# A sparse first mixture of experts in a graph network on one core: tokens go to slots of two experts, in place of eight dense experts

## The chip, the cores and the metric

The kernel runs on one core of a Trainium2 chip. The metric is the device time of one execution, in microseconds (us). Engines are named as the profile names them: PE is TensorE, DVE VectorE, ACT ScalarE, POOL GpSimd, and SP SyncE, which here only issues DMAs. Everything is computed in float32 where no other type is named.

## The reference

A graph network over 3125 nodes with 256 features, padded to 3200 rows, which are 25 blocks of 128. Four residual layers, each on a layer norm of x:

```
x = x + gnn0(layernorm(x), src, dst, edge attributes)      # equivariant convolution, 53125 edges
x = x + ffn0(layernorm(x))                                 # first mixture: 8 experts, top 2
x = x + gnn1(layernorm(x), edges)                          # three attention layers
x = x + ffn1(layernorm(x), edges)                          # second mixture: 4 experts, top 2
```

The first mixture, and the radial network of the first layer, which are what the change touches:

```
xn = (x - mu) * rsqrt(var + eps) * gamma + beta
logits = xn @ Wr + br                                      # 256 -> 8
top_vals, top_idx = top_k(logits, 2);  w = softmax(top_vals)
for e in range(8):                                         # W1 256x512, W2 512x256
    y += w_full[:, e] * (gelu(xn @ W1[e] + b1[e]) @ W2[e] + b2[e])

hid = silu(edge_length_embedded @ fc_w0 / sqrt(8))         # per edge: 8 -> 64
w = hid @ fc_w1 / sqrt(64)                                 # 64 -> 256, weights of the messages
```

Only two of a token's eight weights in w_full are not zero.

## The kernel before

The kernel is a sequence of stages. Each stage has its own program for each engine, and the engines meet at a barrier at the end of a stage. Within one, they hand work over by counting semaphores. Order: the inputs are loaded and the edges sorted by target (to about 700 us), the equivariant layer (to about 1725), the first mixture (to 2574), three attention layers, a second sort and a router, the second mixture (5855 to 6256), and the store.

Equivariant layer, stage eqe. It goes through 112 steps of four blocks of 128 edges. In a step PE turns the radial inputs of the four blocks (8 columns each, so a tile of 128x32) into attrT of 32x128 (L957), computes the hidden layer from it with two matmuls over 32 rows against fc0, in which the four blocks' weights stand on a diagonal (L950), computes the message weights (L983), and adds up messages by target with matmuls against 0/1 matrices (L970, L973). DVE multiplies messages and adds the sums into acc (L896), ACT scales the 0/1 matrices and copies, POOL gathers the sources' rows with indirect DMAs (L835).

First mixture. Stage moet: for each of the 25 blocks PE turns the normed rows and computes the eight logits. ACT keeps the turned rows in xnT. Stage gate: DVE ranks the eight logits of each token and makes gates, which are zero except for the first two ranks (L1092). Stage moeb: the gates times b2 are added into x. Stage moee: for each of the eight experts in turn, over all 3200 tokens, PE computes the hidden layer in 320 columns at a time with the weights stationary (L1223). ACT applies gelu with the bias (L1267), PE computes the second layer (L1238), and DVE adds gate times result into x (L1284). SP loads an expert's weights into one of two buffers (L1202, L1204) while the other expert runs. The second mixture runs through the same function with four experts, and the change leaves it as it is.

## Time and profile before

| what | before |
|---|---|
| time, median of 3 runs | 6273.4 us (6266.53 to 6281.11) |
| profiled execution: time, span | 6274.06 us, 6272.2 us |
| PE busy over the span | 4956.0 us, 79% |
| DVE, ACT, POOL busy | 3671.1, 1430.8, 2848.2 us |
| mean granted clock of PE | 0.794 |
| first mixture, logits to last sum into x | 1780 to 2573.6 us |

Busy shares are averages over stages with different limits. A granted clock of 1.00 is the 2.4 GHz level of TensorE, one of 0.50 the 1.2 GHz level.

### The profile page before, as it was taken

The page shows a single profiled execution, that of the slowest core. Times are in us where ns is not written, and L with a number is a line of the kernel's source. Part 1 is how long each engine was busy: PE and PEld are TensorE (multiplying, and loading weights), DVE is VectorE, ACT ScalarE, POOL GpSimd, SP SyncE. Part 2 cuts the span into 40 slices and gives each one's busy share as a digit, 9 for nine tenths or more (in the row PEclk, how much of TensorE's full clock was granted, in tenths as well). Part 3 has the DMA queues.
Part 4 walks back from the last instruction along what each step waited for, and adds up shares of the span by engine and source line. Part 5 has one row for each costly group of instructions (what it writes and reads, how often), then busy time and mean ns, then how long its engine had stood idle before and what let it go on. Part 6 is the DMA issues. An engine that isn't in the chain of part 4 may idle for free. (4 is left out here: it accounts for less than half of the span.)

```text
span 6272.2 us, 103491 instructions
## 1 busy us (share of the span) xinstructions
PE 4956.0 (79%) x24404; PEld 3671.3 (59%) x24405; DVE 3671.1 (59%) x12275; ACT 1430.8 (23%) x4657; POOL 2848.2 (45%) x2834
## 2 busy tenths in 40 slices
PE   6999589999949999657874787657783997466698
PEld 3666367777737777545553555435552565455477
DVE  7777557777651111367874777757778775345211
ACT  0333157777622222200001000000000232000221
POOL 1777235555200000177753777277770575676000
PEclk9999999999959999876776777767776555555699
DMA  2000122222200000144433444244440000111000
GB/s 70 6 6 6 36 63 72 72 72 73 39 15 7 13 13 7 56 125 118 125 78 104 119 126 119 52 133 116 125 108 7 1 1 4 43 35 14 14 14 20
DMA packets 177630, 349.36 MB, mean 56 GB/s; under 512 B 65854, under 2 KB 109684, under 8 KB 170612
## 3 DMA queue, kind: packets, MB, share of 16 engines
q0 software_dynamic: 118912, 244.83, 16.0%
q1 hardware_dynamic: 58484, 102.02, 4.6%
q8 instruction: 73, 1.20, 0.1%
q14 instruction: 161, 1.32, 0.1%
HBM read 322.00 MB, written 24.65 MB: 55 GB/s over the span
## 5 line engine op out<-in xcount | busy, mean ns | idle before, releaser
L1376 POOL DMA_INDIRECT att_ring<-gat_table,att_idx x1344 | 1409.8, 1049 | 1473.4 <-ACT att_idx L1385 1064.8
L1623 PE MATMUL att_sum_ps<-att_ring,att_pick 128*128 128x260 f32 x2688 | 998.8, 535 | 238.6 <-DVE att_ring L1510 234.2
L1623 PEld LDWEIGHTS att_sum_ps<-att_ring,att_pick 128*128 128x128 f32 x2688 | 678.3, 265 | 439.6 <-DVE gats_acc L1519 199.0
L1519 DVE TENSOR_TENSOR gats_acc<-gats_acc,att_sum_ps 128x260 f32 x1344 | 561.0, 417 | 116.5 <-PE att_sum_ps L1623 93.1
L835 POOL DMA_INDIRECT eqe_got<-table,eqe_idx x448 | 423.7, 946 | 397.3 <-ACT eqe_idx L911 285.8
L1510 DVE TENSOR_TENSOR att_ring<-att_ring 128x256 f32<-128x256 f32 x1344 | 558.1, 416 | 1.3
L918 ACT ACTIVATE eqe_spick<-eqe_pick,recs_rec 128x128 f32<-128x128 f32 x1792 | 546.2, 388 | 45.0 <-PE eqe_sum_ps L973 45.0
L1223 PE MATMUL moee_h_ps<-moe_xnT,moee_w 128*128 128x320 f32 x1920 | 531.4, 436 | 20.4 <-DMA moee_w<-in_L_ffn_W 15.5
L1238 PE MATMUL moee_y_ps<-moee_w,moee_h 128*128 128x256 f32 x2400 | 525.8, 379 | 0.0
L1238 PEld LDWEIGHTS moee_y_ps<-moee_w,moee_h 128*128 128x128 f32 x2400 | 456.0, 190 | 67.1
L540 POOL DMA_INDIRECT gnn_sorted<-sortg_rec_out,sortg_place_i x420 | 411.7, 980 | 147.7 <-issue 128.8
L1223 PEld LDWEIGHTS moee_h_ps<-moe_xnT,moee_w 128*128 128x128 f32 x1920 | 367.1, 192 | 174.4 <-issue 29.7
L1284 DVE SCALAR_TENSOR_TENSOR all_x<-moee_y_ps,moe_gates,all_x 128x256 f32<-128x256 f32 x200 | 96.7, 484 | 609.0 <-PE moee_y_ps L1238 609.0
L1267 ACT ACTIVATE moee_h<-moee_h_ps,moee_b 128x320 f32<-128x320 f32 x480 | 253.1, 527 | 754.2 <-PE moee_h_ps L1223 754.2
L1376 POOL DMA_INDIRECT attr_ring<-route_table,attr_idx x320 | 318.6, 996 | 170.6 <-issue 91.4
L1577 PE MATMUL att_d_ps<-gat_dst,att_od 128*128 x4032 | 345.4, 175 | 57.2 <-DVE att_od L1416 40.9
L896 DVE TENSOR_TENSOR eq_acc<-eq_acc,eqe_sum_ps 128x512 f32 x448 | 305.2, 681 | 138.1 <-PE eqe_sum_ps L973 137.8
L973 PEld LDWEIGHTS eqe_sum_ps<-eqe_msg,eqe_spick 128*128 128x128 f32 x2688 | 370.9, 192 | 23.2
L1577 PEld LDWEIGHTS att_d_ps<-gat_dst,att_od 128*128 128x128 bf16 x4032 | 282.2, 101 | 174.4 <-issue 97.9
L973 PE MATMUL eqe_sum_ps<-eqe_msg,eqe_spick 128*128 128x128 f32 x2688 | 372.5, 275 | 0.0
L492 PE MATMUL sortg_at_ps<-sortg_snap,sortg_blkT 26*128 26x128 f32 x840 | 332.3, 497 | 0.0
L540 POOL DMA_INDIRECT route_sorted<-sortr_rec_out,sortr_place_i x288 | 281.6, 978 | 106.5 <-issue 88.6
(513 smaller groups left out, 7619.5 us busy)
## 6 DMA issues: line engine op xcount, KB each, us to landing
att_od<-low_row SPq DMA_DIRECT2D x42, 1024.0 KB
att_ring<-gat_table,att_idx POOLq DMA_INDIRECT x1344, 2.9
moee_w<-in_L_ffn_W SPq DMA_DIRECT2D x24, 512.0 KB, 4.6
attr_od<-low_row SPq DMA_DIRECT2D x10, 1024.0 KB
gat_table<-gatn_row SPq DMA_DIRECT2D x75, 130.0 KB, 2.1
eqe_got<-table,eqe_idx POOLq DMA_INDIRECT x448, 2.7
gnn_sorted<-sortg_rec_out,sortg_place_i POOLq DMA_INDIRECT x420, 2.1
attr_ring<-route_table,attr_idx POOLq DMA_INDIRECT x320, 2.4
```

The costliest lines, as they stand in the source:

```text
L492: nc.tensor.matmul(at_ps[s % 2][:, q * P:(q + 1) * P], blkT[s % 2][0:H, q * P:(q + 1) * P], snap[s % 2][0:H, q * P:(q + 1) * P], start=Tru ...
L540: nc.gpsimd.indirect_dma_start(sorted_dram, bass.IndirectOffsetOnAxis(ap=place_i[s][:, q:q + 1], axis=0), rec_out[s][:, q * W:(q + 1) * W] ...
L835: nc.gpsimd.indirect_dma_start(got[s][:, t * D:(t + 1) * D], None, table[:, 0:D], bass.IndirectOffsetOnAxis(ap=idx[s][:, t:t + 1], axis=0) ...
L918: last = nc.scalar.activation(spick[(s + 1) % 2][:, (t * 4 + c) * P:(t * 4 + c + 1) * P], pick[(s + 1) % 2][:, t * P:(t + 1) * P], ACT.Cop ...
L973: mm = nc.tensor.matmul(o[:, 4 + c::3 - c], lhs[:, (c + 1) * P:(c + 2) * P], m[:, 4:6 + c:c + 1], start=False, stop=c == 2, skip_group_che ...
L1223: mm = nc.tensor.matmul(h_ps[c % 4][:, 0:half], w1_s[s][:, k * HID + m * P:k * HID + (m + 1) * P], xnT[:, k * NPAD + gr * NG + r * half:k ...
L1238: mm = nc.tensor.matmul(y_ps[c % 2][:, 0:D], h[v % 2][:, m * NG + j * P:m * NG + (j + 1) * P], w2_s[s][:, m * D:(m + 1) * D], start=m == 0 ...
L1376: nc.gpsimd.indirect_dma_start(ring[:, k * F:(k + 1) * F], None, table, bass.IndirectOffsetOnAxis(ap=idx[h][:, q * G + t:q * G + t + 1], a ...
L1510: return nc.vector.tensor_tensor(v, v, row[:, 4 * hd:].unsqueeze(2).to_broadcast([P, 4, hd]), ALU.mult)
L1519: nc.vector.tensor_tensor(dst, dst, sum_ps[t][:, 0:F], ALU.add).then_inc(added, 1)
L1577: mm = nc.tensor.matmul(d_ps[:, 0:P].rearrange("p (h t) -> p t h", h=4)[:, k], od[h][:, k * P:(k + 1) * P], dst3[:, ds(blks.of[k % 16] * 1 ...
L1623: nc.tensor.matmul(sum_ps[t][:, 0:F], pick[q % 2][:, t * P:(t + 1) * P], half[h][:, k], start=True, stop=True).then_inc(summed, 1)
```

## The change

The first mixture no longer computes every expert for every token. Each token's row is written into two slots, one for each of its experts, of an array xs in memory, in which every expert has a run of slots that starts at a multiple of 128. 57 tiles of 128 slots hold any distribution, (2 x 3200 + 8 x 127) / 128 rounded down. Each tile belongs to one expert. In detail:

- clear: at the start of the kernel DVE zeroes a 128x256 tile, and one DMA on ACT's queue writes it to all 57 tiles of xs. The wait for it stands before the scatter.
- moet: xnT is no longer kept. SP's queue gets, behind the router's weights, the loads of all eight experts' weights and of the biases, broadcast over 128 rows: 18 DMAs.
- slots: DVE works out from the ranks each token's two slots and weights, and each tile's expert; two matmuls count tokens.
- moes: POOL issues 50 indirect DMAs, which scatter xn into xs.
- moee: 57 tiles, written out one after the other. Per tile v SP loads 128 rows; PE turns them (turn), computes 128x512 with the rows stationary (first_layer), turns that in four pieces (turn_hidden), and computes the second layer (second_layer). PE's rounds hold these for tiles v+3, v+2, v+1 and v. DVE copies the turned rows, adds b1, and adds b2; ACT applies gelu; SP stores the result to ys. The tile's expert is read into a register, from which the weights are addressed, eight tiles at a time.
- moec: 50 indirect gathers from ys on POOL, and for each a multiply-add into x on DVE.
- eqe: fc0, the radial inputs and attrT have 128 rows in place of 32, the additional ones zero. L957 now turns a 128x128 tile, L950 works on 128 rows.
- b1 of the first mixture is no longer transposed on the host.

PE in the expert stage. Before, a stretch of one expert, where the hidden layer of one group of tokens goes over to the second layer of the group ahead of it (moee_h_ps and moee_y_ps are the two layers' results):

```order
L1223 MATMUL moee_h_ps<-moe_xnT,moee_w_0 128x320 x2
L1221 REGISTER_ALU
L1223 MATMUL moee_h_ps<-moe_xnT,moee_w_0 128x320 x2
L1236 ISA
L1238 MATMUL moee_y_ps<-moee_w_0,moee_h 128x256 x4
L1236 REGISTER_ALU
L1238 MATMUL moee_y_ps<-moee_w_0,moee_h 128x256 x4
```

Now, one round of PE (xT is the turned rows, pre the first layer before gelu, h the turned hidden layer):

```order
L1240 MATMUL moee_xT_ps<-all_ident,moee_rows 128x128 x2
L1250 ISA
L1250 MATMUL moee_pre_ps<-moe_w,moee_xT 128x512
L1250 ISA
L1250 MATMUL moee_pre_ps<-moe_w,moee_xT 128x512
L1259 MATMUL moee_h_ps<-all_ident,moee_pre 128x128 x4
L1267 REGISTER_ALU
L1267 MATMUL moee_y_ps<-moe_w,moee_h 128x256
L1267 ISA
L1267 MATMUL moee_y_ps<-moe_w,moee_h 128x256
```

Two more such second-layer matmuls close the round. Six transposes per tile are new, and the tokens are now the stationary side of the first layer.

SP in the expert stage. Before, an expert's weights, behind the wait for a free buffer:

```order
L1201 DMA moee_b_0<-in_L_ffn_b 128x4
L1202 ISA
L1202 DMA moee_w_0<-in_L_ffn_W 128x2x512
L1204 DMA moee_w_0<-in_L_ffn_W 128x4x256
```

Now, rows in and results out, in turns:

```order
L1218 DMA moee_rows<-xs 128x256 x5
L1225 DMA ys<-moee_y 128x256
L1218 DMA moee_rows<-xs 128x256
L1225 DMA ys<-moee_y 128x256
```

The weights' loads moved ahead to the logits stage. A load of rows now stands on the queue behind the store of the tile five before it.

POOL around the expert stage. Before there was nothing between the gating and the attention layers (gate_ramp is the gating's, att_ring the attention's):

```order
L1064 IOTA gate_ramp 128x8
L1061 UNCONDITIONAL_BRANCH
L179 ISA x5
L1366 UNCONDITIONAL_BRANCH
L1376 DMA att_ring<-gat_table,att_idx 128x260 x64
```

Now:

```order
L1082 IOTA slots_tile_f 1x64
L1079 UNCONDITIONAL_BRANCH
L179 ISA
L1189 UNCONDITIONAL_BRANCH
L1194 DMA xs<-ffn_xn,moe_slot 7296x256 x50
L1188 UNCONDITIONAL_BRANCH
L179 ISA x2
L1325 UNCONDITIONAL_BRANCH
L1330 DMA moec_got<-ys,moe_slot 128x256 x50
```

The 50 scatters stand in a stage ahead of the tiles, the 50 gathers in one behind them.

```diff
...
-            fc0 = M.sb("fc0", [G * 8, G * MUL])
+            fc0 = M.sb("fc0", [P, G * MUL])
-            attr = [M.sb(f"attr{s}", [P, G * 8]) for s in range(2)]
-            attrT = M.sb("attrT", [G * 8, P])
+            attrT = M.sb("attrT", [P, P])
...
+                    for t in attr:
+                        nc.gpsimd.memset(t[:, :], 0.0).then_inc(cleared, 1)
...
+                    act.wait_ge(cleared, 5)
...
-                            nc.scalar.activation(attr[s % 2][:, :].rearrange("p (t f) -> p t f", t=G),
+                            nc.scalar.activation(attr[s % 2][:, 0:G * 8].rearrange("p (t f) -> p t f", t=G),
...
-                            nc.scalar.activation(attrT[:, :], small_ps[0:G * 8, 0:P], ACT.Copy).then_inc(copied, 1)
+                            nc.scalar.activation(attrT[:, :], small_ps[:, 0:P], ACT.Copy).then_inc(copied, 1)
...
-                            nc.tensor.transpose(small_ps[0:G * 8, 0:P], attr[s % 2][:, :],
+                            nc.tensor.transpose(small_ps[:, 0:P], attr[s % 2][:, :],
...
+HID = 512
+SLOTS_0 = (2 * NPAD + 8 * (P - 1)) // P
+SLOT_GROUP = 8
...
+                nc.tensor.matmul(in_ps[:, 0:NB * n], C.upper[:, :], chosen[:, :], start=True, stop=True)
+                nc.tensor.matmul(of_ps[:, 0:NB * n], ones[:, :], chosen[:, :], start=True,
+                                 stop=True).then_inc(counted, 1)
+                nc.vector.tensor_scalar(chosen[:, :], rank[:, :], 1.5, None, ALU.is_lt).then_inc(marked, 1)
...
+                    link(nc.vector.tensor_scalar(first[:, :], rank[:, :], float(k), None, ALU.is_equal))
+                    link(nc.vector.tensor_tensor(prod[:, :], first[:, :], place[:, :], ALU.mult))
+                    link(nc.vector.tensor_reduce(sum_f[:, :], by_block(prod), AX.X, ALU.add))
+                    link(nc.vector.tensor_copy(slot[:, k * NB:(k + 1) * NB], sum_f[:, :]))
...
+                    loads(sp, weights_in, [(b1_s[:, :], broadcast_rows(a[b1].rearrange("e h -> (e h)"))),
+                                           (b2_s[:, :], broadcast_rows(a[b2].rearrange("e d -> (e d)")))])
+                    for e in range(n):
+                        loads(sp, weights_in, [
+                            (w1_s[:, e * KD * HID:(e + 1) * KD * HID].rearrange("p (k h) -> p k h", k=KD),
+                             a[w1][e:e + 1, :, :].rearrange("o (k p) h -> p (o k) h", p=P)),
+                            (w2_s[:, e * KH * D:(e + 1) * KH * D].rearrange("p (k d) -> p k d", k=KH),
+                             a[w2][e:e + 1, :, :].rearrange("o (k p) d -> p (o k) d", p=P))])
...
+        gating(nc, tag, logits, gates, n, rank)
+        expert_slots(nc, C, L, gates, rank, slot, weight, expert_of, n)
...
+                    pool.wait_ge(xs_cleared, 16)
+                    for b in range(NB):
+                        for k in range(2):
+                            nc.gpsimd.indirect_dma_start(
+                                xs, bass.IndirectOffsetOnAxis(ap=slot[:, k * NB + b:k * NB + b + 1], axis=0),
+                                xn[:, b * D:(b + 1) * D], None).then_inc(sent, 16)
+                    pool.wait_ge(sent, 16 * 2 * NB)
...
+                    def load(v):
+                        after(sp, turned, v - 3)
+                        sp.dma_start(rows[v % 4][:, :], xs[v * P:(v + 1) * P, :]).then_inc(came[v % 4], 16)
+                    for v in range(4):
+                        load(v)
+                    for v in range(T):
+                        if v + 4 < T:
+                            load(v + 4)
+                        sp.wait_ge(finished, v + 1)
+                        sp.dma_start(ys[v * P:(v + 1) * P, :], y[v % 3][:, :]).then_inc(stored[v % 3], 16)
+                    for s in range(3):
...
+                    def turn(v):
+                        pe.wait_ge(came[v % 4], v // 4 * 16 + 16)
+                        after(pe, copied, v - 1)
+                        for k in range(KD):
+                            mm = nc.tensor.transpose(xT_ps[v % 2][:, k * P:(k + 1) * P],
+                                                     rows[v % 4][:, k * P:(k + 1) * P], C.ident[:, :])
+                        mm.then_inc(turned, 1)
...
+                    def first_layer(v):
+                        if v % SLOT_GROUP == 0:
+                            experts[v // SLOT_GROUP % 2].load(v // SLOT_GROUP)
+                        pe.wait_ge(copied, v + 1)
+                        after(pe, biased, v - 1)
+                        for k in range(KD):
+                            mm = nc.tensor.matmul(pre_ps[v % 2][:, :], xT[v % 2][:, k * P:(k + 1) * P],
+                                                  w1_s[:, ds(expert(v) * (KD * HID) + k * HID, HID)],
+                                                  start=k == 0, stop=k == KD - 1)
+                        mm.then_inc(up, 1)
...
+                    def turn_hidden(v):
+                        for m in range(KH):
+                            mm = nc.tensor.transpose(h_ps[v % 2][:, m * P:(m + 1) * P],
+                                                     pre[v % 2][:, m * P:(m + 1) * P], C.ident[:, :])
+                        mm.then_inc(flipped, 1)
...
+                    def second_layer(v):
+                            mm = nc.tensor.matmul(y_ps[v % 2][:, 0:D], h[v % 2][:, m * P:(m + 1) * P],
+                                                  w2_s[:, ds(expert(v) * (KH * D) + m * D, D)],
+                                                  start=m == 0, stop=m == KH - 1)
+                        mm.then_inc(down, 1)
...
+                    pe.wait_ge(weights_in, 16 * (2 * n + 2))
+                    for v in range(-3, T):
+                        if v + 3 < T:
+                            turn(v + 3)
+                        if 0 <= v + 2 < T:
+                            first_layer(v + 2)
+                        if 0 <= v + 1 < T:
+                            turn_hidden(v + 1)
+                        if v >= 0:
+                            second_layer(v)
...
+                        nc.scalar.activation(h[v % 2][:, :], h_ps[v % 2][:, :], ACT.Gelu).then_inc(gelued, 1)
...
+                    for v in range(-3, T):
+                        if v + 3 < T:
+                            dve.wait_ge(turned, v + 4)
+                            nc.vector.tensor_copy(xT[(v + 3) % 2][:, :], xT_ps[(v + 3) % 2][:, 0:D]).then_inc(copied, 1)
+                        if 0 <= v + 2 < T:
...
+                            nc.vector.tensor_tensor(pre[(v + 2) % 2][:, :], pre_ps[(v + 2) % 2][:, :],
+                                                    b1_s[:, ds(expert(v + 2) * HID, HID)], ALU.add).then_inc(biased, 1)
...
+                            dve.wait_ge(down, v + 1)
+
+                            after(dve, stored[v % 3], v // 3 * 16)
+                            nc.vector.tensor_tensor(y[v % 3][:, :], y_ps[v % 2][:, 0:D],
+                                                    b2_s[:, ds(expert(v) * D, D)], ALU.add).then_inc(finished, 1)
...
+                    for v in range(2 * NB):
+                        after(pool, added, v - 7)
+                        b, k = v // 2, v % 2
+                        nc.gpsimd.indirect_dma_start(
+                            got[v % 8][:, :], None, ys,
+                            bass.IndirectOffsetOnAxis(ap=slot[:, k * NB + b:k * NB + b + 1], axis=0)
+                        ).then_inc(came[v % 8], 16)
...
+                        xb = x[:, b * D:(b + 1) * D]
+                        nc.vector.scalar_tensor_tensor(xb, got[v % 8][:, :], weight[:, k * NB + b:k * NB + b + 1], xb,
+                                                       ALU.mult, ALU.add).then_inc(added, 1)
...
+                nc.vector.memset(nothing[:, :], 0.0).then_inc(zeroed, 1)
+                act.dma_start(xs.rearrange("(t p) d -> p t d", p=P),
+                              nothing[:, :].unsqueeze(1).to_broadcast([P, SLOTS_0, D])).then_inc(cleared, 16)
...
+        xs = nc.dram_tensor("xs", [SLOTS_0 * P, D], F32).ap()
+        ys = nc.dram_tensor("ys", [SLOTS_0 * P, D], F32).ap()
+        nothing = S.sb("nothing", [P, D])
+        clear_slots(nc, xs, nothing, xs_cleared)
...
-                        experts(nc, C, "0", xn, x, 8, a, "L0_ffn_W1", "L0_ffn_b1", "L0_ffn_W2", "L0_ffn_b2",
-                                wr="L0_ffn_Wr", br="L0_ffn_br")
+                        sparse_experts(nc, C, "0", xn, x, 8, a, "L0_ffn_W1", "L0_ffn_b1", "L0_ffn_W2", "L0_ffn_b2",
+                                       "L0_ffn_Wr", "L0_ffn_br", xs, ys, xs_cleared)
...
```

## Rows read from the trace of the kernel before

**Rows 1.** Windows of the first mixture: window, us, busy by engine (instructions), PEclk, DMA, GB/s

```profile
1779.00:1815.00 36.00, 30.16 (x150) 29.50 (x150) 10.00 (x51) 17.55 (x50) 0.00 (x0) 0.50 0.01 1
1815.00:1829.00 14.00, 0.00 (x0) 0.00 (x0) 12.26 (x26) 1.65 (x2) 0.14 (x1) 0.50 0.00 0
1875.00:1881.00 6.00, 6.00 (x13) 3.88 (x14) 0.00 (x0) 2.08 (x3) 0.00 (x0) 0.55 0.34 114
1881.00:2564.00 683.00, 679.59 (x2829) 536.51 (x2828) 93.84 (x194) 171.54 (x321) 0.00 (x0) 1.00 0.03 9
```

**Rows 2.** Timeline, ends of the gating and experts: start, us, engine, line, idle before

```profile
1828.11 0.37 DVE L1092 TENSOR_TENSOR moe_gates<-moe_gates,gate_top 128x200 f32<-128x200 f32 x1
1829.37 0.30 SPq L1159 DMA_DIRECT2D moeb_b<-in_L_ffn_b  x1
2573.07 0.48 DVE L1284 SCALAR_TENSOR_TENSOR all_x<-moee_y_ps,moe_gates,all_x 128x256 f32<-128x256 f32 x1 [1.24 <-PE moee_y_ps L1238]
```

**Rows 3.** Timeline of PE in one step of the equivariant layer

```profile
1404.83 0.83 PE L973 MATMUL eqe_sum_ps<-eqe_msg,eqe_spick 128*128 128x128 f32 x6
1405.59 0.71 PE L950 MATMUL eqe_hid_ps<-eqe_attrT,eqe_fc 32*128 32x128 f32 x4
1406.22 0.28 PE L957 MATMUL eqe_small_ps<-all_ident,eqe_attr 128*32 128x128 f32 x1
1406.35 0.60 PE L970 MATMUL eqe_sum_ps<-eqe_msg,eqe_spick 128*128 128x256 f32 x2
1406.78 0.83 PE L973 MATMUL eqe_sum_ps<-eqe_msg,eqe_spick 128*128 128x128 f32 x6
1407.45 1.02 PE L983 MATMUL eqe_w_ps<-eqe_fc,eqe_hid 128*128 128x512 f32 x2
1408.31 0.59 PE L970 MATMUL eqe_sum_ps<-eqe_msg,eqe_spick 128*128 128x256 f32 x2
```

**Rows 4.** Windows of the equivariant layer's end and of the attention's node projection

```profile
1694.00:1714.00 20.00, 19.84 (x173) 18.52 (x173) 9.83 (x29) 18.10 (x56) 0.00 (x0) 1.00 0.00 0
2606.00:2634.00 28.00, 28.00 (x140) 22.24 (x138) 11.41 (x46) 15.57 (x44) 0.00 (x0) 0.97 0.31 105
```

**Rows 5.** Groups of PE in 2606 to 2634: count, busy us, mean ns, idle

```profile
L1685 PE MATMUL gatn_o_ps<-gatn_w,gatn_turned 128*128 128x264 f32 x94 | 26.4, 404 | 0.0
L123 PE MATMUL gatn_t_ps<-all_ident,gatn_block_in 128*128 128x128 f32 x46 | 9.0, 279 | 0.0
```

**Rows 6.** Groups of DVE and ACT, whole span

```profile
L1692 DVE COPY gatn_row<-gatn_o_ps 128x260 f32<-128x260 f32 x75 | 32.1, 429 | 61.8 <-PE gatn_o_ps L1685 61.8
L896 DVE TENSOR_TENSOR eq_acc<-eq_acc,eqe_sum_ps 128x512 f32 x448 | 305.2, 681 | 138.1 <-PE eqe_sum_ps L973 137.8
L1496 DVE TENSOR_TENSOR gats_acc<-gats_acc,att_f_ps 128x256 f32 x42 | 17.7, 420 | 101.3 <-issue 101.3
L1267 ACT ACTIVATE moee_h<-moee_h_ps,moee_b 128x320 f32<-128x320 f32 x480 | 253.1, 527 | 754.2 <-PE moee_h_ps L1223 754.2
```

**Rows 7.** DMA issues: count, KB each, median us from issue to landing

```profile
moee_w<-in_L_ffn_W SPq DMA_DIRECT2D x24, 512.0 KB, 4.6
gat_table<-gatn_row SPq DMA_DIRECT2D x75, 130.0 KB, 2.1
eqe_got<-table,eqe_idx POOLq DMA_INDIRECT x448, 2.7
gnn_sorted<-sortg_rec_out,sortg_place_i POOLq DMA_INDIRECT x420, 2.1
```

**Rows 8.** Groups of POOL's indirect DMAs, whole span

```profile
L540 POOL DMA_INDIRECT gnn_sorted<-sortg_rec_out,sortg_place_i x420 | 411.7, 980 | 147.7 <-issue 128.8 <-DVE sortg_place_i L449 18.9
L835 POOL DMA_INDIRECT eqe_got<-table,eqe_idx x448 | 423.7, 946 | 397.3 <-ACT eqe_idx L911 285.8 <-issue 111.6
```

**Rows 9.** Window of the first loads

```profile
4.00:24.00 20.00, 0.00 (x0) 0.00 (x0) 0.62 (x3) 0.00 (x0) 0.20 (x1) 1.00 0.98 351
```

**Rows 10.** Timeline, the sort's first instruction behind its loads

```profile
27.04 0.38 DVE L293 CAST sortg_key<-sortg_dst_i 128x420 f32<-128x420 int32 x1 [16.51 <-DMA sortg_rec<-in_gnn_attr]
```

**Rows 11.** Window of the equivariant layer's edge loop

```profile
849.00:1675.00 826.00, 795.00 (x4592) 629.15 (x4592) 633.55 (x1121) 623.15 (x2239) 419.86 (x444) 1.00 0.26 71
```

More of the change, by code:

```diff
@@ L154, with __init__ @@
 class Blocks:
-    def __init__(self, eng, name, block_of):
-        self.eng, self.block_of = eng, block_of
-        self.regs = [eng.alloc_register(f"{name}{t}") for t in range(RING * G)]
+    def __init__(self, eng, name, block_of, many=RING * G, top=NB - 1):
+        self.eng, self.block_of, self.many, self.top = eng, block_of, many, top
+        self.regs = [eng.alloc_register(f"{name}{t}") for t in range(many)]
     def load(self, i):
-        self.eng.load(self.regs, self.block_of[0:1, ds(i * (RING * G), RING * G)])
-        self.of = [self.eng.snap(r, min_val=0, max_val=NB - 1) for r in self.regs]
+        self.eng.load(self.regs, self.block_of[0:1, ds(i * self.many, self.many)])
+        self.of = [self.eng.snap(r, min_val=0, max_val=self.top) for r in self.regs]
 class Scope:
@@ L792, in equivariant_layer @@
             got = [M.sb(f"got{s}", [P, G * D]) for s in range(RING)]
-            attr = [M.sb(f"attr{s}", [P, G * 8]) for s in range(2)]
-            attrT = M.sb("attrT", [G * 8, P])
+            attr = [M.sb(f"attr{s}", [P, P]) for s in range(2)]
+            attrT = M.sb("attrT", [P, P])
             hid = [M.sb(f"hid{s}", [2 * MUL, G * MUL]) for s in range(2)]
@@ L816, in _ @@
                 def _(sp):
-                    sp.wait_ge(cleared, 3)
+                    sp.wait_ge(cleared, 5)
                     loads(sp, ld, [(fc0[8 * t:8 * t + 8, MUL * t:MUL * t + MUL], a["L0_gnn_fc_w0"])
@@ L845, in _ @@
                     nc.vector.memset(acc[:, :], 0.0).then_inc(cleared, 1)
-                    dve.wait_ge(cleared, 3)
+                    dve.wait_ge(cleared, 5)
                     dve.wait_ge(ld, 16 * (G + 8))
@@ L1042, in broadcast_rows, with gating @@
 def broadcast_rows(ap):
     return ap.partition_broadcast(P)
-def gating(nc, tag, logits, gates, n):
+def gating(nc, tag, logits, gates, n, rank=None):
     with Scope(nc, f"gate{tag}") as L:
@@ L1053, in gating @@
         early = L.sb("early", [P, n * n])
-        rank = L.sb("rank", [P, NB * n])
+        rank = rank or L.sb("rank", [P, NB * n])
         top = L.sb("top", [P, NB])
@@ L1097, in _ @@
                 nc.scalar.activation(gates[:, :], gates[:, :], ACT.Exp).then_inc(expd, 1)
-HID = 512
 def experts(nc, C, tag, xn, x, n, a, w1, b1, w2, b2, wr=None, br=None, gates=None):
@@ L1880, in _, with clear_slots @@
                 sp.dma_start(x[0:N - full * P, full * D:], x_in[full * P:N, :]).then_inc(got, 16)
+def clear_slots(nc, xs, nothing, cleared):
+    with Scope(nc, "clear") as L:
+        zeroed = L.sem("zeroed")
+        with nc.Block() as block:
+            @block.vector
+            def _(dve):
+                nc.vector.memset(nothing[:, :], 0.0).then_inc(zeroed, 1)
+            @block.scalar
+            def _(act):
+                act.wait_ge(zeroed, 1)
+                act.dma_start(xs.rearrange("(t p) d -> p t d", p=P),
+                              nothing[:, :].unsqueeze(1).to_broadcast([P, SLOTS_0, D])).then_inc(cleared, 16)
 def nodes_loaded(nc, got):
@@ L1912, in program @@
         x_got = S.sem("x_got")
+        xs_cleared = S.sem("xs_cleared")
+        xs = nc.dram_tensor("xs", [SLOTS_0 * P, D], F32).ap()
+        ys = nc.dram_tensor("ys", [SLOTS_0 * P, D], F32).ap()
+        nothing = S.sb("nothing", [P, D])
+        clear_slots(nc, xs, nothing, xs_cleared)
         load_nodes(nc, a["x"], x, x_got)
@@ L1996, in layout @@
     a["node_vec1"] = np.ascontiguousarray(z.reshape(NB, P).T)
-    for b in ("L0_ffn_b1", "L1_ffn_b1"):
-        a[b] = np.ascontiguousarray(a[b].reshape(-1, P).T)
+    a["L1_ffn_b1"] = np.ascontiguousarray(a["L1_ffn_b1"].reshape(-1, P).T)
     return a
```

162 lines of the change are left out of this document (added).

## The prediction

> **What bounds the kernel now.** I read the windows by stage first. Through the stretch of the dense experts, 1881 to 2564, PE is busy 679.6 of 683 us at a granted clock of 1.00, while DVE has 94 us and ACT 172 [rows 1]: this stage is as long as its matmuls. Then the timeline for the stage's ends: the gates are ready at 1828.11 + 0.37 = 1828.48 and the last product is added into x at 2573.07 + 0.48 = 2573.55 [rows 2]. Between them lie the spreading of the gates over blocks (1829 to 1868, which the change drops) and the eight experts: 745.1 us, nothing of which survives. What takes its place (slots, scatter, 57 tiles, gather) follows as one chain, since each stage opens with a barrier, so I add it up as a sequence. All later stages have the same code, and I cost them at nothing.
>
> **Tiles on PE.** The timeline of the equivariant layer gives durations at full clock, by the distance from one group's start to the next; a matmul of the code is two records there. Two records of 512 columns take 1408.31 - 1407.45 = 0.86 us, two of 256 columns 1406.78 - 1406.35 = 0.43, six of 128 columns 1407.45 - 1406.78 = 0.67, that is 0.111 each [rows 3]. A 128x128 transpose is one record; in the projection of the attention nodes 140 records fill 28 us [rows 4], of which 94 have 264 columns (0.215 x 264/256 = 0.22 us each) and 46 are transposes [rows 5]: (28 - 94 x 0.22)/46 = 0.16 us. A tile has 2 + 4 transposes, 2 first-layer matmuls of 512 columns and 4 second-layer matmuls of 256: 6 x 0.16 + 4 x 0.43 + 8 x 0.215 = 0.96 + 1.72 + 1.72 = 4.4 us; I take 4.43. 57 tiles: 252.5 us. The number of tiles is fixed in the code, so it doesn't hang on how the router spreads the tokens.
>
> Does anything else in the tile last longer? DVE copies 128x256 (0.43 for a copy of 128x260), adds a bias over 128x512 (0.68) and adds 128x256 (0.42) [rows 6]: 1.5 us. ACT's gelu of 128x512 is 0.53 x 512/320 = 0.84 at most [rows 6]. Neither comes near 4.43, and PE has put three other pieces between any two steps of one tile, so their answers are there in time. The tight one is SP, which issues the load of tile v+5 only behind the store of tile v, and so behind DVE's last add. From the end of PE's round v: add 0.42, two issues of 0.3 [rows 2, 6], landing 2.1 for a transfer of 130 KB [rows 7], handoffs of 0.5 in all: 3.6 us, and PE has one whole round of 4.43 before it wants those rows. Slack 0.8 us. If landing took the 4.6 us of the 512 KB loads [rows 7], this path would be 6.1, two rounds would take 6.1 + 4.43 and a tile 5.27: the rival B.
>
> PE and DVE each read eight expert numbers from memory into registers every eight tiles. The nearest row is the line that follows such a read in the attention loop: 101.3 us of idle by issue over 42 = 2.4 us [rows 6]. At the low end it falls into the queue's slack (0), at the high end 8 x 2.4 = 19. I take 0 to 3 of it, within the next term. Entry and exit of the tile stage: barrier and register reads 3, first rows 2.1, filling and draining the pipeline 5, and a PE that starts at the lower clock, as 1875:1881 with 0.55 did [rows 1] (6 us at half rate lose 3): 16 us with the rest. Stage: 268.5, from 254 (all of it hidden) to 303 (register reads in full, 15 by SP).
>
> **Slots.** About 33 small DVE operations in a chain with two PE matmuls. The gating has 26 DVE instructions of like size in 14 us [rows 1], but some of them are 8 times wider: 14, from 11 to 18.
>
> **Dispatch and combine.** 50 indirect scatters and 50 indirect gathers, each of 128 rows of 1 KB, all issued by POOL one behind the other. The sort's scatters: 411.7 busy + 128.8 by issue over 420 = 1.29 us each; the layer's gathers of the same row size: 423.7 + 111.6 over 448 = 1.20 [rows 8]. Landing 2.1 to 2.7 [rows 7]. With all idle of the sort's row it is 1.33. Dispatch: 1 + 50 x 1.29 + 2.1 = 68 (63 at 1.20, 70 at 1.33). Combine, at 1.25 between the two: 50 x 1.25 + 2.7 + 0.5 for the last add + 1 barrier = 67 (64 to 71); eight buffers cover 8 x 1.2 = 9.6 us against 2.7 of landing. Nothing lies beside either, because barriers stand on both sides: whole cost on the path.
>
> Sum in place of 745.1: 268.5 + 14 + 68 + 67 = 417.5, so -328 (ends: 254 + 11 + 63 + 64 = 392 and 303 + 18 + 70 + 71 = 462, -353 to -283).
>
> **Logits.** In 1779 to 1815 PE works 30 of 36 us at 0.50 and ACT 17.6 of 36 [rows 1]; the change drops a copy per block and puts 18 loads of together 11.5 MB on SP there. The weights have until the dispatch ends, 36 + 14 + 14 + 68 = 132 us, and at 351 GB/s [rows 9] they take 33: covered. -1 (from -4 to +1).
>
> **Clearing the slots.** 57 x 128 rows of 1 KB, 7.47 MB, are written at the start while the loads of the inputs run: from 4 to 24 us the DMA engines are busy 0.98 of the time at 351 GB/s [rows 9], and DVE waits 16.5 us for the last load, till 27.04 [rows 10]. If the clear takes its turn among them, that load comes up to 7.47 MB / 351 GB/s = 21 us later; if it stays behind them, only the new block at the front is paid, 2 us. I take +20 (2 to 26), since the share of 0.98 leaves no room. By the Trainium skill, "DMA: Bandwidth & Descriptors", section "Issuing engines are not separate DMA queues", DMAs of all issuing engines run on the same 16 and interleave; by that rule it is the 21, by separate paths it would be the 2. The trace has no stretch with two large transfers of different engines at once.
>
> **Padded radial layer.** Per step four hidden-layer records on 32 rows take 1406.22 - 1405.59 = 0.63, 0.157 each against 0.111 for records of the same 128 columns on 128 rows, and six records ahead of them last 1405.59 - 1404.83 = 0.76 against 0.67 where no narrow one follows [rows 3]. If the width alone causes this, a step saves 4 x 0.046 + 0.09 = 0.27, and 112 steps 30 us at most; PE is busy 795 of 826 us there [rows 11], so that it can come through. Against it: the narrow transposes become whole ones (0.13 against 0.16, 112 x 0.03 to 0.07 = 3 to 8 us), and DVE and ACT are busy 634 and 623 of 826, not far behind. -15 (from -30 to +8). The Trainium skill, "TensorE: Matmul & The Clock Gate", section "Why this matters for your kernels", says that a single matmul over 32 rows lasts as long as one over 128; by that this term is 0 and the time 5965. The trace disagrees, 0.157 against 0.111.
>
> **Sum.** -328 - 1 + 20 - 15 = -324. The profiled execution took 6274.1 (span 6272.2 and 1.9 around it), 0.7 above the median of the runs: 6274 - 324 = **5950**. With every end added, 6274 - 353 - 4 + 2 - 30 = 5889 to 6274 - 283 + 1 + 26 + 8 = 6026.
>
> **Rivals.**
> B, the rows' queue decides the tiles: 5.27 us by the working above, 57 x 0.84 = +48, 5998. For it: only one round of cover. Against: transfers of like size land in 2.1.
> C, the tile loop runs at half clock. For it: the logits stage, transposes with short matmuls between, has 0.50 [rows 1]. Against: the end of the equivariant layer and the node projection, also transposes with matmuls, are granted 1.00 and 0.97 [rows 4]; PE is without gaps there, as I expect it in the tiles. Price: 57 x 4.43 = +252, 6203.
> D, the other side: tiles don't overlap, each waits for its own load, its copies and its store. One tile alone is 2.1 + 0.32 + 0.43 + 1.72 + 0.68 + 0.64 + 0.84 + 1.72 + 0.42 + 2.1 = 11 us, and with PE so idle at half clock (4.4 more) 15.4: 57 x 11 = +627, 6575. It decides from 4.43 + 324/57 = 10.1 us per tile. For it: rows, register reads and queue orders all hang on one another over two buffers. Against: the orders on PE and DVE leave one to three tiles between producer and consumer.
> F, indirect DMAs of 1 KB cost twice as much, 2.5 us each, because 128 KB land at about 100 GB/s at that pace and all of it goes out of or into one array in memory: +125, 6075. Against: the attention ring and the gathers of the layer move such rows at 1.20 [rows 8].
> E, the padding does nothing: 5965, within the forecast's range.
>
> **How the numbers follow.** Forecast 0.76 with E in it, own range 5889 to 6026; B 0.11, C 0.05, F 0.04, D 0.04. The range for 8 in 10 is 5890 to 6050: it holds the forecast nearly whole and B, and leaves C, D and most of F out. A measurement of this kernel tells 0.2%, 12.5 us, from no change. All but D lie far below, so faster 0.955, slower 0.035, and 0.01 for a mixture that lands within 12.5 us.
>
> **What would show it.** Right: PE busy over 90% of the tile stage at clock 1.00 and about 4.4 us from tile to tile; scatters and gathers at 1.2 to 1.3 us on POOL with PE idle beside them for some 150 us; the first cast of the sort near 47 us; the radial layer some 15 us shorter. Wrong: PE waiting for the rows or for DVE once per tile (B, D), a clock near 0.5 there (C), POOL waiting between indirect DMAs (F), an unmoved sort start (the clear hides), a radial layer as long as before (E).

## The result, and the profile after

The changed kernel takes 5910.2 us (median of 4 runs, 5905.0 to 5921.4) against 6270.9 before: a ratio of 0.9425, 95% interval 0.9407 to 0.9443, or 361 us less. The forecast of 5950 lies 40 us above it, inside its own range. The profiled execution took 5904.96 us with a span of 5903.2.

The difference by stage, from the timelines of the two profiled executions (what is "forecast" is the term on record):

| stretch | before | after | change | forecast |
|---|---|---|---|---|
| start to the sort's first cast (loads, clear) | 27.04 | 42.19 | +15.2 | +20 |
| first cast to the clearing of acc, 829.72 and 844.58 | 802.7 | 802.4 | -0.3 | 0 |
| to the last sum into acc, end 1675.24 and 1662.98 (radial layer) | 845.5 | 818.4 | -27.1 | -15 |
| to the gates' end, 1828.48 and 1816.09 | 153.2 | 153.1 | -0.1 | -1 |
| to the next layer norm, 2574.61 and 2213.98 (mixture) | 746.1 | 397.9 | -348.2 | -328 |
| to the end of the span | 3697.6 | 3689.2 | -8.4 | 0 |

The last line can't be put down to the change. From that layer norm to the first matmul of the second sort (attention layers only), the twelve kernels profiled here, which all have the same code there, took from 2242 to 2256 us. Before has 2254.7 and the changed kernel 2243.1. Without this line the profile gives 361, as the medians do.

Inside the mixture, after: slots 1816.09 to 1828.73, 12.6 us (forecast 14). Dispatch to the first load of rows at 1899.71, 71.0 (68). Tiles to the first gather at 2146.12, 246.4 (268.5). Combine to 2213.98, 67.9, of which 1.1 is the barrier that before has too (67). The windows of the changed kernel, in the columns of [rows 1], for the radial layer's loop, the logits, the tiles' start and the tiles:

```profile
864.00:1663.00 799.00, 758.20 (x4592) 620.37 (x4592) 636.49 (x1121) 623.61 (x2239) 421.74 (x444) 1.00 0.27 73
1768.00:1803.00 35.00, 29.97 (x150) 29.54 (x150) 4.17 (x25) 17.54 (x50) 0.00 (x0) 0.50 0.94 331
1899.00:1906.00 7.00, 3.64 (x7) 1.75 (x8) 0.82 (x2) 1.28 (x1) 0.00 (x0) 0.50 0.32 94
1920.00:2130.00 210.00, 209.09 (x913) 143.66 (x912) 73.18 (x151) 30.45 (x51) 0.00 (x0) 1.00 0.21 64
```

In the tiles PE is busy 209.1 of 210 us at a granted clock of 1.00, DVE 73 and ACT 30: the stage is bound by PE, as the dense one was. In the logits the DMA engines carry 331 GB/s of weights, and that stage is as long as before. One round of PE in the timeline of the changed kernel:

```profile
1922.04 0.38 PE L1240 MATMUL moee_xT_ps<-all_ident,moee_rows 128*128 128x128 f32 x2
1922.26 1.88 PE L1250 MATMUL moee_pre_ps<-moe_w,moee_xT 128*128 x4
1923.98 0.60 PE L1259 MATMUL moee_h_ps<-all_ident,moee_pre 128*128 128x128 f32 x4
1924.41 1.89 PE L1267 MATMUL moee_y_ps<-moe_w,moee_h 128*128 x8
1926.14 0.38 PE L1240 MATMUL moee_xT_ps<-all_ident,moee_rows 128*128 128x128 f32 x2
```

By distance of starts the two transposes take 0.22, the first layer 1.72, the four transposes 0.43, the second layer 1.73: 4.10 us. The two layers are within a hundredth of what [rows 3] gave (1.72 each). The transposes take 0.11 each, where I had 0.16.

POOL's indirect DMAs, by group (columns of [rows 8]), and their landing (columns of [rows 7]):

```profile
L1194 POOL DMA_INDIRECT xs<-ffn_xn,moe_slot x50 | 48.0, 961 | 28.1 <-issue 14.9 <-PEq L1188 13.1
L1330 POOL DMA_INDIRECT moec_got<-ys,moe_slot x50 | 47.3, 946 | 267.8 <-PEq L1324 252.8 <-issue 14.6 <-DVE all_x L1343 0.3
```

```profile
xs<-ffn_xn,moe_slot POOLq DMA_INDIRECT x50, 2.4
moec_got<-ys,moe_slot POOLq DMA_INDIRECT x50, 2.7
moee_rows<-xs SPq DMA_DIRECT2D x57, 128.0 KB, 2.1
```

(48.0 + 14.9)/50 = 1.26 and (47.3 + 14.6)/50 = 1.24 us each: rows of 1 KB go at the pace of [rows 8].

### The profile page after: what moved, and what is told of

The parts are those of the page before. It is cut to its first block and busy times, and to the rows that moved or that the text cites. A ratio compares the mean times of both kernels' runs of the same rounds, so it can differ in the third digit from the quotient of the medians.

```text
span 5903.2 us, 99019 instructions
## 1 busy us (share of the span) xinstructions
PE 4427.3 (75%) x22479; PEld 3260.8 (55%) x22480; DVE 3678.9 (62%) x12278; ACT 1282.7 (22%) x4341; POOL 2934.5 (50%) x2937
## 3 DMA queue, kind: packets, MB, share of 16 engines
q10 hardware_dynamic: 7312, 7.47, 0.4%
q8 instruction: 77, 1.26, 0.1%
## 5 line engine op out<-in xcount | busy, mean ns | idle before, releaser
L974 PE MATMUL eqe_sum_ps<-eqe_msg,eqe_spick 128*128 128x256 f32 x896 | 269.5, 382 | 38.9 <-DVE eq_acc L898 38.6
L868 DVE TENSOR_TENSOR eqe_msg<-eqe_w_ps,eqe_got 128x384 f32<-128x384 f32 x448 | 245.6, 548 | 5.1 <-PE eqe_w_ps L987 5.1
L492 PEld LDWEIGHTS sortg_at_ps<-sortg_snap,sortg_blkT 26*128 26x128 f32 x840 | 208.5, 306 | 60.3 <-issue 28.0
L1588 DVE SCALAR_TENSOR_TENSOR all_x<-moee_y_ps,route_gates,all_x 128x256 f32<-128x256 f32 x100 | 48.4, 484 | 309.5 <-PE moee_y_ps L1542 309.5
L1806 DVE TENSOR_TENSOR att_pick<-all_ramp,gnn_glow 128x512 f32<-128x512 f32 x336 | 229.6, 683 | 13.4 <-issue 4.4
## 6 DMA issues: line engine op xcount, KB each, us to landing
xs<-all_nothing ACTq DMA_DIRECT2D x1, 7296.0 KB, 41.4
```

The source lines that it names most:

```text
L492: nc.tensor.matmul(at_ps[s % 2][:, q * P:(q + 1) * P], blkT[s % 2][0:H, q * P:(q + 1) * P], snap[s % 2][0:H, q * P:(q + 1) * P], start=Tru ...
L974: nc.tensor.matmul(o[:, 0:4], lhs[:, 0:P], m[:, 0:4], start=True, stop=False, skip_group_check=True)
```

## The experiments

### The radial layer: is it the number of rows, and per what?

The loop is taken from the first scaling of the radial weights to the start of the last sum into acc: 826.1 us before (848.4 to 1674.5), 798.8 after. First the padding by itself on the kernel before:

```diff
-            fc0 = M.sb("fc0", [G * 8, G * MUL])
+            fc0 = M.sb("fc0", [P, G * MUL])
...
-            attrT = M.sb("attrT", [G * 8, P])
+            attrT = M.sb("attrT", [P, P])
```

> The kernel before with the padded radial layer alone (eight dense experts stay). Two theories of what the padding gives agree here: 'change of width' (PE doesn't take in the next weights ahead of time when the number of rows changes between matmuls) and 'slow record' (each 32-row record lasts 0.157 us in place of 0.111): edge loop 826 to about 799 us, time 27 below before, some 6244. Theory 'width costs nothing, and the 27 us of the changed kernel are chance or come from elsewhere': edge loop 826, time as before, 6271.

Measured: 6245.7 against 6274.9 us, ratio 0.9960 (0.9946 to 0.9975), loop 799.5. The padding alone gives 27 us in the loop, and the interval lies below 1: it is not chance. What gives it shows in the timelines of the weight loads (PEld) and matmuls (PE) around the hidden layer. The kernel before:

```profile
1404.61 0.85 PEld L973 LDWEIGHTS eqe_sum_ps<-eqe_msg,eqe_spick 128*128 128x128 f32 x6
1405.59 0.52 PEld L950 LDWEIGHTS eqe_hid_ps<-eqe_attrT,eqe_fc 32*128 32x128 f32 x4
1406.22 0.10 PEld L957 LDWEIGHTS eqe_small_ps<-all_ident,eqe_attr 128*32 128x32 f32 x1
```

The changed kernel:

```profile
1400.04 0.85 PEld L977 LDWEIGHTS eqe_sum_ps<-eqe_msg,eqe_spick 128*128 128x128 f32 x6
1400.81 0.53 PEld L954 LDWEIGHTS eqe_hid_ps<-eqe_attrT,eqe_fc 128*128 128x128 f32 x4
1400.92 0.61 PE L954 MATMUL eqe_hid_ps<-eqe_attrT,eqe_fc 128*128 128x128 f32 x4
1401.36 0.27 PE L961 MATMUL eqe_small_ps<-all_ident,eqe_attr 128*128 128x128 f32 x1
1401.47 0.60 PE L974 MATMUL eqe_sum_ps<-eqe_msg,eqe_spick 128*128 128x256 f32 x2
```

With 128 rows the load of the hidden layer's weights starts at 1400.81, 0.11 ahead of its matmul, behind the work of the matmuls before. With 32 rows load and matmul start together at 1405.59 [rows 3], and the same holds again at 1406.22, where 128 rows follow 32. The four records take 1401.36 - 1400.92 = 0.44 us in place of 0.63, and the six ahead of them 0.67 in place of 0.76. So I doubted the prediction's "0.157 per record" and doubled the narrow records on the kernel before:

```diff
-                            for k in range(2):
+                            for k in (0, 1, 0, 1):
                                 mm = nc.tensor.matmul(hid_ps[:, k * P:(k + 1) * P], fc0[:, k * P:(k + 1) * P],
```

> The kernel before with each pair of hidden-layer matmuls on 32 rows issued twice (same result; 8 records in place of 4 per step). 'Change of rows', a cost per change and not per record: the four additional records cost 4 x 0.111 = 0.44 us per step, 8 records take 0.63 + 0.44 = 1.07 us from their start to the transpose's, the edge loop is 826 + 50 = 876. 'Slow record': 4 x 0.157 = 0.63 per step, 1.26 us, 826 + 70 = 896.

Measured: loop 865.2 (849.0 to 1714.1), 6305.0 us in one run. The loop is 39 longer, less than both theories said. PE's busy time rose by 51, from 795.0 [rows 11] to 846.3, and its waits for DVE's sums into acc fell by 12, from 29.2 to 17.2: part of the work landed in gaps that PE had. The window of the loop and the timeline, which decides:

```profile
849.00:1714.00 865.00, 846.28 (x5040) 680.43 (x5040) 634.15 (x1121) 623.30 (x2239) 420.81 (x444) 1.00 0.25 67
```

```profile
1402.96 1.15 PE L950 MATMUL eqe_hid_ps<-eqe_attrT,eqe_fc 32*128 32x128 f32 x8
1404.05 0.29 PE L957 MATMUL eqe_small_ps<-all_ident,eqe_attr 128*32 128x128 f32 x1
```

Eight records take 1.09 us, four took 0.63: an additional narrow record costs 0.46/4 = 0.115 us, like a whole one (0.111). The cost stands at the change of rows, not in the record. Is it any number of rows below 128? The hidden layer on 64 rows:

```diff
-            fc0 = M.sb("fc0", [P, G * MUL])
+            fc0 = M.sb("fc0", [P // 2, G * MUL])
...
-            attrT = M.sb("attrT", [P, P])
+            attrT = M.sb("attrT", [P // 2, P])
...
-                            nc.scalar.activation(attrT[:, :], small_ps[:, 0:P], ACT.Copy).then_inc(copied, 1)
+                            nc.scalar.activation(attrT[:, :], small_ps[0:P // 2, 0:P], ACT.Copy).then_inc(copied, 1)
```

> The changed kernel with the hidden layer on 64 rows in place of 128 (transposes stay whole). 'Change of rows' at any number other than 128: the cost is back whole, edge loop about 826 us, and the weights of the hidden layer are loaded only when the matmul ahead has ended. 'Slow record, in proportion to the missing rows': half of it, about 812. 'Only 32 rows are slow': 799.

Measured: loop 828.6 (863.7 to 1692.3), all of the gain gone, 5944.6 us in one run.

```profile
1399.79 0.71 PE L954 MATMUL eqe_hid_ps<-eqe_attrT,eqe_fc 64*128 64x128 f32 x4
1400.42 0.33 PE L961 MATMUL eqe_small_ps<-all_ident,eqe_attr 128*128 128x128 f32 x1
1400.59 0.60 PE L974 MATMUL eqe_sum_ps<-eqe_msg,eqe_spick 128*128 128x256 f32 x2
```

0.63 for the four again, and 0.17 for the transpose behind them in place of 0.11. 64 rows are as dear as 32. Last, the transposes narrow, the hidden layer on 128 rows:

```diff
-                            nc.tensor.transpose(small_ps[:, 0:P], attr[s % 2][:, :],
+                            nc.tensor.transpose(small_ps[0:G * 8, 0:P], attr[s % 2][:, :],
```

> The changed kernel with the transposes of the radial inputs narrow again (32 columns, copied into the first 32 rows of attrT), while the hidden layer keeps its 128 rows. 'Change of rows': all of the gain comes from the hidden layer's rows, edge loop stays 799 us, within 3. 'The narrow transpose costs too': the loop is longer by 0.1 to 0.2 us x 112 = 10 to 20 us, 809 to 819.

Measured: loop 798.9, 5911.9 us in one run. A transpose with 32 columns of weights costs no more than a whole one: here only the rows that are summed over count.

### The clear

```diff
-        clear_slots(nc, xs, nothing, xs_cleared)
         load_nodes(nc, a["x"], x, x_got)
...
                     nodes_loaded(nc, x_got)
+                    clear_slots(nc, xs, nothing, xs_cleared)
                     equivariant_layer(nc, C, T, a, E, block_of, x, table)
```

> The changed kernel with the clearing of the slots issued after the sort, ahead of the equivariant layer, in place of ahead of the input loads. 'The clear takes its share of the DMA engines from the loads': the first cast of the sort goes back from 42.2 to about 28 us and the time falls by 13 to 15, to about 5896; the clear itself costs about 2 us for its stage. 'The 15 us come from elsewhere, or the clear disturbs the table's stores as much': the time stays within 5 of the changed kernel.

Measured: 5897.8 against 6271.2 us, ratio 0.9403 (0.9387 to 0.9419), first cast at 26.9, clearing of acc at 831.4, where before has 829.7: the 15 us at the front are gone and 1.7 are paid for the clear's own stage. That is 12 us below the changed kernel's 5910.2; the two ratios' intervals overlap, so it is the trace that shows the gain. The clear's 7.47 MB then land in 23.4 us, and nothing waits for them. How they delay the loads shows on SP's queue. The changed kernel:

```profile
4.47 0.41 ACTq L2199 DMA_DIRECT2D xs<-all_nothing  x1
6.19 12.95 SPq L2184 DMA_DIRECT2D all_x<-in_x  x1
19.96 2.79 SPq L276 DMA_DIRECT2D sortg_src_i<-in_gnn_src  x1
42.19 0.38 DVE L293 CAST sortg_key<-sortg_dst_i 128x420 f32<-128x420 int32 x1 [21.67 <-DMA sortg_rec<-in_gnn_attr]
```

With the clear late:

```profile
4.55 4.50 SPq L2184 DMA_DIRECT2D all_x<-in_x  x1
9.88 1.34 SPq L276 DMA_DIRECT2D sortg_src_i<-in_gnn_src  x1
```

SP needs 12.95 us in place of 4.5 to issue the rest of x, so the sort's loads stand behind it until 19.96, and then they share the engines as well. A second clear was to tell sharing from mere bytes:

```diff
                 act.dma_start(xs.rearrange("(t p) d -> p t d", p=P),
                               nothing[:, :].unsqueeze(1).to_broadcast([P, SLOTS_0, D])).then_inc(cleared, 16)
+                act.dma_start(more.rearrange("(t p) d -> p t d", p=P),
+                              nothing[:, :].unsqueeze(1).to_broadcast([P, SLOTS_0, D])).then_inc(cleared, 16)
```

> The changed kernel with a second clear of the same 7.47 MB into another array behind the first on ACT's queue. 'Two queues share the engines half and half while both have work': when the first clear ends (45.9 us) the loads have ended too (42.2), so the second clear costs nothing at the first cast, which stays at 42 to 43; 'all bytes issued at the start land before the last load': 15 to 20 more, first cast at 57 to 62.

Measured: first cast at 60.0, 17.8 later, one run of 5929.0 us. It looks like the second theory, but the queues show something else:

```profile
4.47 0.41 ACTq L2199 DMA_DIRECT2D xs<-all_nothing  x1
4.91 17.56 ACTq L2201 DMA_DIRECT2D xs_more<-all_nothing  x1
23.28 0.45 SPq L2181 DMA_DIRECT2D all_x<-in_x  x1
```

ACT took 17.56 us to issue the second clear, the barrier of the clear's stage waited for ACT, and SP's first load went out at 23.28 in place of 5.68. From there to the cast it is 36.7 us, 36.5 in the changed kernel (from 5.68), and 22.9 with the clear late (from 4.04): beside a clear the same loads take 14 us longer. The run therefore does not decide between the two theories. It shows a third cost that neither had: here the issue itself blocked, with 7.47 MB ahead of it on the queue.

### The tiles

Which path is hidden behind a round of PE? SP's loads one tile later:

```diff
-                    for v in range(4):
+                    for v in range(3):
                         load(v)
                     for v in range(T):
-                        if v + 4 < T:
-                            load(v + 4)
+                        if v + 3 < T:
+                            load(v + 3)
```

> The changed kernel with the loads of the rows one tile later on SP's queue (three in flight ahead of the loop in place of four), so that the load which a round of PE begins with stands behind the store of the round just ended. My theory of the cover: the path from the end of a round over DVE's add (0.42), store and load issue (0.8) and landing (2.1) is about 3.3 us and is hidden behind one round of 4.1; here it is bare, a tile takes 4.1 + 3.3 = 7.4 us, the stage 246 + 188 = 434, the time about 6098; more if PE's clock falls for its waiting. Rival, rows are loaded long before they are needed: the tile grows by less than 1 us, the stage by less than 57.

Measured: 6168.1 us in one run. From the gates' end to the next layer norm 650.7 us in place of 397.9, 253 more or 4.4 per tile. Its timeline:

```profile
2003.24 0.42 DVE L1317 TENSOR_TENSOR moee_y<-moee_y_ps,moe_b 128x256 f32<-128x256 f32 x1 [2.49 <-PE moee_y_ps L1267]
2003.69 0.32 SPq L1225 DMA_DIRECT2D ys<-moee_y  x1
2004.06 0.43 SPq L1218 DMA_DIRECT2D moee_rows<-xs  x1
2006.26 0.69 PE L1240 MATMUL moee_xT_ps<-all_ident,moee_rows 128*128 128x128 f32 x2 [3.17 <-DMA moee_rows<-xs]
2006.74 3.62 PE L1250 MATMUL moee_pre_ps<-moe_w,moee_xT 128*128 x4
```

PE waits 3.17 us for the rows, as expected (3.3): add, store, load, landing. Such waits make 168 us over the stage. The rest is the clock: in this round the first layer takes 3.4 us to the next group (from 2006.74 to 2010.16) in place of 1.72, in the round before it 2.4, and the granted clock over the stage is 0.84:

```profile
1910.00:2390.00 480.00, 308.12 (x982) 187.42 (x981) 84.42 (x165) 32.84 (x55) 0.00 (x0) 0.84 0.10 29
```

So the recurrence that the prediction feared in rival B is real. It is 3.2 us long, and one round of 4.10 covers it with 0.9 to spare.

Does PE alone set the tile? W1 as the stationary side, which leaves the hidden layer turned as the second layer needs it:

```diff
-                            mm = nc.tensor.matmul(pre_ps[v % 2][:, :], xT[v % 2][:, k * P:(k + 1) * P],
-                                                  w1_s[:, ds(expert(v) * (KD * HID) + k * HID, HID)],
-                                                  start=k == 0, stop=k == KD - 1)
+                        for m in range(KH):
+                            for k in range(KD):
+                                mm = nc.tensor.matmul(pre_ps[v % 2][:, m * P:(m + 1) * P],
+                                                      w1_now[v % 2][:, k * HID + m * P:k * HID + (m + 1) * P],
+                                                      xT[v % 2][:, k * P:(k + 1) * P],
+                                                      start=k == 0, stop=k == KD - 1)
...
-                        if 0 <= v + 1 < T:
-                            turn_hidden(v + 1)
...
+                        nc.scalar.activation(w1_now[v % 2][:, :], w1_s[:, ds(e * (KD * HID), KD * HID)],
+                                             ACT.Copy).then_inc(laid, 1)
```

> The changed kernel with the first layer computed the other way round: the expert's W1 is the stationary side (ACT copies it into one of two fixed buffers per tile), the rows the moving side, so that the hidden layer comes out turned and the four transposes of it per tile fall away; b1 is added by DVE along the partitions. 'PE bounds the tiles': a tile loses 4 x 0.11 and gains 16 x 0.111 - 1.72 = 0.06, 4.10 to 3.72 us, the stage 246 to 225, the time about 22 lower. 'SP's load behind the store bounds below 4.1': the tile stays near 4.0. 'ACT's copy of 128x1024 is late': PE waits for it, the tile is not shorter.

Measured: 5890.3 against 6271.2 us, ratio 0.9393 (0.9377 to 0.9409). A round, in the timeline of PE:

```profile
1991.72 0.38 PE L1242 MATMUL moee_xT_ps<-all_ident,moee_rows 128*128 128x128 f32 x2
1991.94 1.95 PE L1254 MATMUL moee_pre_ps<-moee_xT,moee_w_now 128*128 128x128 f32 x16
1993.73 1.89 PE L1264 MATMUL moee_y_ps<-moe_w,moee_h 128*128 x8
1995.46 0.38 PE L1242 MATMUL moee_xT_ps<-all_ident,moee_rows 128*128 128x128 f32 x2
```

3.74 us, by 0.36 shorter: PE sets the tile. From the gates' end to the next layer norm it is 380.8 us, 17 less, where 57 x 0.36 would be 21. With a shorter round the cover is thinner: PE and its weight loads were left waiting for rows 13 times in this run and 10 times in the changed kernel, the first rows included.

### Scatters and tiles in one stage

```diff
-                    pool.wait_ge(sent, 16 * 2 * NB)
...
+                    sp.wait_ge(sent, 16 * 2 * NB)
                     for v in range(4):
                         load(v)
```

> The changed kernel with the 50 scatters put into the tiles' stage: SP's first load of rows waits for them, no barrier stands between. In the changed kernel 6.4 us pass from the end of POOL's last scatter instruction (1893.3) to the first load of rows (1899.7), where landing explains 1.4 (2.4 from the start of the instruction). 'The end of a stage with POOL's DMAs costs the rest': the gap shrinks to 2 us and the time from the first scatter to the first row load from 69.4 to about 65. 'The last scatters land late': the gap stays at 5 to 6.

Measured: 64.5 us from the first scatter (1829.3) to the first load of rows (1893.8), in place of 69.4. The last scatter and the first load in the changed kernel, and then in this run:

```profile
1892.32 0.96 POOL L1194 DMA_INDIRECT xs<-ffn_xn,moe_slot  x1 [0.30 <-issue]
1899.71 3.19 SPq L1218 DMA_DIRECT2D moee_rows<-xs  x5
```

```profile
1891.34 0.96 POOL L1207 DMA_INDIRECT xs<-ffn_xn,moe_slot  x1 [0.30 <-issue]
1893.77 3.24 SPq L1215 DMA_DIRECT2D moee_rows<-xs  x5
```

The gap is 1.5 in place of 6.4. The time of the single run, 5906.4, can't tell 5 us. So it was the end of the scatters' stage, not late landing; what in that end takes the 5 us is not shown. The end of the combine may have the same: 3.3 us from the last sum to the layer norm, 1.1 before. That one was not tried.

### All three edits together

> The changed kernel with the three edits together: clear behind the sort, W1 as the stationary side with no transposes of the hidden layer, scatters in the tiles' stage. If the gains add up: 12 + 20 + 4 = 36 below the changed kernel, 5874 of 6271 before, ratio 0.937. If the edits share a cover (say, SP's path becomes the bound of the tiles at 3.7 us), less than 30.

Measured: 5877.9 against 6264.3 us, ratio 0.9387 (0.9374 to 0.9399), clear of the changed kernel's 0.9425 (0.9407 to 0.9443). In the profile the layer norm behind the mixture starts at 2178.8 in place of 2214.0, 35 us earlier, so in the stages that were edited the gains add up. The ratio shows 0.0038, some 24 us; the two medians, taken at different times, differ by 32. In this profile the attention layers took 2253.2 against 2243.1 in that of the changed kernel, inside the spread named above. Whether that is all of the missing 11 us stays open.

## Why the prediction held, and where its steps missed

The main reading held: the dense stage was PE's, the sparse one is PE's at full clock, and dispatch and combine stand bare on both sides of it. Rivals B, C, D and F fell. PE has 1 us of gaps in 210, the clock is 1.00, indirect DMAs go at 1.25, tiles overlap.

**Transposes (mis-sized).** The step was "(28 - 94 x 0.22)/46 = 0.16". Measured 0.11. A remainder of a window holds all that the division left out, and the timeline of the kernel before shows what that was:

```profile
2611.54 0.38 PE L123 MATMUL gatn_t_ps<-all_ident,gatn_block_in 128*128 128x128 f32 x2
2611.75 1.06 PE L1685 MATMUL gatn_o_ps<-gatn_w,gatn_turned 128*128 128x264 f32 x4
2612.65 0.38 PE L123 MATMUL gatn_t_ps<-all_ident,gatn_block_in 128*128 128x128 f32 x2
2612.95 1.13 PE L1685 MATMUL gatn_o_ps<-gatn_w,gatn_turned 128*128 128x264 f32 x4
2613.92 0.38 PE L123 MATMUL gatn_t_ps<-all_ident,gatn_block_in 128*128 128x128 f32 x2
```

Two transposes take 0.21 or 0.30 to the next group, and four records of 264 columns 0.90 or 0.97, so up to 0.24 each where I had 0.22. The first 2 us of the window, 2606 to 2608, were at a granted clock of 0.64. The nearer row was there: six records of 128 columns at 0.111 [rows 3]. It cost 57 x (4.43 - 4.10) = 19 us of the 22 by which the tile stage came out shorter.

**Entry and exit.** 16 forecast, 246.4 - 57 x 4.10 = 12.7 measured. The tiles' start was granted 0.50, as forecast. The register reads, bounded from 0 to 19, cost less than 3.2: so much more than 53 x 4.10 is what the 53 rounds from 1909.46 to 2130.13 take. In it are seven waits of weight loads for rows, 2.8 us in all and partly beside PE's work. Five of them follow a load of rows whose issue took SP 1.25 to 1.45 us in place of 0.43, which uses up the 0.9 to spare. The longest gap of PE itself, 0.63 at 1968.46, stands in a round in which the rows came late and registers are read.

**Radial layer (bound right, value wrong).** The upper bound, 0.27 a step or 30 us, was nearly met with 27. I took half of it because ACT and DVE stood close behind. Measured, PE's busy time fell by 37 (795.0 to 758.2, 0.33 a step), and its waits for DVE's sums into acc rose by 9 (29.2 to 38.6): the neighbours took a quarter, not half. As the bound was too small for PE alone, that it lies so near 27 is in part luck. The 3 to 8 us that I set against it for whole transposes were not there: the loop with narrow ones is as long. The cause was wrong as well: "0.157 per record" is a cost per change of rows, spread over four records. The Trainium skill, "TensorE: Matmul & The Clock Gate", section "Why this matters for your kernels", says that a single matmul over 32 rows lasts as long as one over 128. The additional record of 0.115 against 0.111 agrees; the prediction's sentence that the trace disagrees was wrong. It is the change that costs. The Trainium skill, "TensorE: Matmul & The Clock Gate", section "Step-by-step: what each phase is for", says that PE takes a weight load ahead of running matmuls when the row groups don't conflict or the load goes to a second buffer. Here loads went ahead between equal numbers of rows and did not between 32 or 64 and 128. Rival E fell with this.

**Clear.** 15 in place of 20, inside 2 to 26, and on the side of a clear that takes its turn among the loads. The late clear shows that the term is real. Why 15 and not 21 is only partly shown: in 24 to 42 us the engines moved more than I divided by, 407 GB/s where the sum had 351, and the clear landed only at 45.9 (4.47 + 41.4), behind the cast at 42.2. The 351 was the mean of a window with a slow start; from 12 to 20 us the kernel before moved 383 GB/s.

```profile
24.00:42.00 18.00, 0.00 (x0) 0.00 (x0) 0.00 (x0) 0.00 (x0) 0.00 (x0) 1.00 1.05 407
```

**Dispatch.** 71.0 for 68: scatters at 1.26 in place of 1.29, but 6.4 us at the end of the stage in place of 2.1. Slots 12.6 for 14, combine 66.8 for 67, logits 0 for -1.

**Range.** 22 of the tiles, 12 of the radial layer and 5 of the clear make 39, with 3 of the dispatch against them. All three erred in the same direction, which is why the time lay near the low end. Of the 40, another 3 are how far the profiled execution, from which the sum started, lay above the median of 6270.9. Two stages left their own ranges: the tiles with 246.4 lie below 254, an end that the terms do not add up to, and the dispatch with 71.0 above 70.

## What to carry to other kernels

Size a new operation by the row with the same shape and clock, and not by what is left of a window. Matmuls over fewer rows amid full ones were worth padding with zeros here, since the change costs and the rows don't. A large one-time transfer belongs where nothing waits for its queue, and a software pipeline should be judged by the one path with the least cover, here the load that stands behind a store.

## What was not expected of the hardware

- Four records over 32 or 64 rows amid records over 128 made a step of the loop 0.24 or 0.27 us longer than four over 128 (27 and 30 us in 112 steps). An additional narrow record costs 0.115.
- An issue on ACT's queue blocked for 17.56 us behind a transfer of 7.47 MB, and SP's issue of x took 12.95 us in place of 4.5 beside it.
- Ending a stage in which POOL had indirect DMAs took about 5 us more than waiting for the same DMAs from SP (gap 6.4 against 1.5).
- A wait of 3.2 us per tile brought PE's granted clock down to 0.84 over the stage; in one of the rounds shown the matmuls behind the wait ran at half speed (3.4 us in place of 1.72).
